# Weighing two batches of the second feed-forward on VectorE, and placing the last layer's table load by hand

### What does this kernel compute?

```python
def _L2_ffn_ref(x, w_gate, w_up, w_down, ln_weight):      # weights (1024,256), (1024,256), (256,1024)
    h = silu(bit_linear(x, w_gate)) * bit_linear(x, w_up)
    h = ln_weight * (h * rsqrt(mean(h * h, -1) + 1e-6))
    return bit_linear(h, w_down)        # rounds each row of h to 8-bit steps of its largest absolute value
def _L3_ffn_ref(x, w_gate_up, w_down):  # 2*704 and 704 wide, rows rounded in the same way
    xq = _ste(x); gate, up = split(xq @ _ste(w_gate_up).T)
    return _ste(silu(gate) * up) @ _ste(w_down).T
x = x + tanh(g_ffn[2]) * _L2_ffn_ref(_layernorm(x), ...)
x = x + tanh(g_xattn[3]) * _L3_xattn_ref(_layernorm(x), ...)
x = x + tanh(g_ffn[3]) * _L3_ffn_ref(_layernorm(x), ...)
```

### What was edited?

GpSimd weighs batches 0 to 5 and no longer 6 and 7, and its wait for VectorE's roundings goes. VectorE rounds batches 2 to 5, then begins the updates; after the update of batch 1 it weighs and rounds batch 6, after that of batch 2 batch 7. ScalarE loads the Silu table by an instruction of its own ahead of the rounding of the last layer's first half. TensorE gets one and then three unread products ahead of the transposes of the second half.

```diff
--- before.py
+++ after.py
@@ -759,14 +759,12 @@
                 pool.wait_ge(f2_amax, PAIRS * (h + 1))
                 nc.gpsimd.tensor_tensor(AMH[:, half], AMS[:, half], HALF[:, half], ALU.pow).then_inc(f2_rms, 1)
 
-            for b in range(B):
-                if b == B - 2:
-                    rms(0)
-                    pool.wait_ge(f2_scaled, 1)
-                    rms(1)
-                    pool.wait_ge(f2_rounded[1], PAIRS)
+            for b in range(B - 2):
                 pool.wait_ge(f2_sq, b + 2)
                 nc.gpsimd.tensor_tensor(H2[:, b, :], H2[:, b, :], LNW[:], ALU.mult).then_inc(f2_weighted, 1)
+            rms(0)
+            pool.wait_ge(f2_scaled, 1)
+            rms(1)
 
             rstd(6)
             rstd_offset(7, 0, 1)
@@ -1146,6 +1144,7 @@
                     nc.scalar.activation(QT[:, :, 2 * j * P:(2 * j + 2) * P].rearrange("p k (b t) -> p k b t", b=2),
                                          ps[:, bank + j % 2, :].rearrange("p (b k t) -> p k b t", b=2, k=KC), ACT.Copy, bias=-MAGIC).then_inc(lnT_done, 1)
 
+            nc.scalar.preload_act_table_set("silu_and_others")
             round_ln7(0)
             integers_l7(FIRST_HALF, 2)
             for b in range(PAIRS, B):
@@ -1664,11 +1663,21 @@
             round_h2(2)
             round_h2(3)
             scale_h2(1)
-            for b in range(PAIRS, B):
+            for b in range(PAIRS, B - 2):
                 round_h2(b)
+
+            def weigh_and_round(b):
+
+                dve.wait_ge(f2_sq, b + 2)
+                dve.wait_ge(f2_weighted, b)
+                nc.vector.tensor_tensor(H2[:, b, :], H2[:, b, :], LNW[:], ALU.mult).then_inc(f2_weighted, 1)
+                round_h2(b)
+
             for b in range(B):
                 dve.wait_ge(f2_down, b + 1)
                 update(5, b, ps[:, F2_DOWN[b % 4], 0:C], DSC[:, b:b + 1])
+                if b in (1, 2):
+                    weigh_and_round(B - 3 + b)
                 if b == B - 2:
                     layer_norm(6, halves=(0,))
             last_moments(6)
@@ -2249,6 +2258,8 @@
                                                         WGUT[:, k, n0 + c0:n0 + c1], start=k == 0, stop=k == KC - 1)
                         last.then_inc(done, 1)
                 if b == 1:
+                    keep_busy(4, f3_up_scaled, 1, 1)
+                    keep_busy(4, l7_scales, 2, 3)
                     transpose_ln(7, SECOND_HALF, 6, rounded, 2 * B)
                 if b == B:
                     keep_busy(0, f3_gate_scaled, B)
```

### Where does the old version spend its time?

One profiled execution on the slowest core, in us unless ns is written; L12 is line 12 of the kernel. 1 busy time (PEld: TensorE's weight loads), 2 busy tenths in 40 slices (PEclk: granted clock), 3 DMA queues, 4 the chain that ended last, 5 costly groups with the idle time before them and its releaser, 6 DMA issues.

```text
span 686.1 us, 10118 instructions
## 1 busy us (share of the span) xinstructions
PE 614.6 (90%) x3398; PEld 438.1 (64%) x3398; DVE 498.1 (73%) x880; ACT 341.2 (50%) x551; POOL 299.0 (44%) x263
## 2 busy tenths in 40 slices
PE   4998998998889999999999999997998676699786
PEld 3556765555567888888888888883555432567553
DVE  6998767998585565657575756557889689753796
ACT  3864354888433333333333333322676647624584
POOL 4001323333435666656666656643333348510164
PEclk9999999999999999999999999999999999999999
DMA  8810004400306343343333343002000000000001
GB/s 290 312 67 32 0 1 136 200 1 3 107 9 214 120 151 117 127 130 107 130 107 133 123 145 126 32 1 73 20 2 1 1 1 1 0 1 0 1 16 47
DMA packets 26937, 52.90 MB, mean 77 GB/s; under 512 B 3106, under 2 KB 15732, under 8 KB 26516
## 3 DMA queue, kind: packets, MB, share of 16 engines
q1 hardware_dynamic: 26900, 52.43, 22.3%
HBM read 49.66 MB, written 2.76 MB: 76 GB/s over the span
## 4 chain that ended last, share of the span: by engine, by line
PE 51%; DVE 12%; ACT 7%; issue 3%; POOL 2%; ACTq 0%; POOLq 0%; DVEq 0%
PE ps L2029 25%; PE ps L2038 12%; PE ps L1929 2%; ACT EX L947 2%; ACT PT L943 1%; PE ps L1770 1%; DVE T L1716 1%; PE ps L2140 1%; PE ps L2180 1%; PE ps L2192 1%; PE ps L2229 1%; DVE SQW L1648 1%; POOL X L632 1%; PE ps L1782 1%; PE ps L2212 1%
## 5 line engine op out<-in xcount | busy, mean ns | idle before, releaser
L732 POOL TENSOR_TENSOR HE<-HE,CE 128x512 f32<-128x512 f32 x64 | 103.4, 1617 | 102.8 <-DVE HE L1494 96.3
L973 ACT ACTIVATE SGE<-ps 128x512 f32<-128x512 f32 x68 | 40.7, 598 | 156.9 <-PE ps L2029 156.9
L1494 DVE TENSOR_TENSOR HE<-SGE,ps 128x512 f32<-128x512 f32 x68 | 46.4, 682 | 82.2 <-ACT SGE L973 82.1
L2029 PE MATMUL ps<-LH,WH 128*128 128x512 f32 x272 | 83.9, 390 | 0.0
L2029 PE MATMUL ps<-LL,WH 128*128 128x512 f32 x272 | 83.8, 389 | 0.0
L2029 PE MATMUL ps<-LH,WL 128*128 128x512 f32 x272 | 83.7, 389 | 0.0
L1500 DVE TENSOR_TENSOR HLE<-HE,HHE 128x512 fp32r<-128x512 f32 x64 | 50.9, 795 | 16.9 <-ACT HHE L980 16.9
L2029 PEld LDWEIGHTS ps<-LL,WH 128*128 128x128 f32 x272 | 51.1, 188 | 10.7
L2029 PEld LDWEIGHTS ps<-LH,WL 128*128 128x128 f32 x272 | 51.0, 188 | 10.6
L2029 PEld LDWEIGHTS ps<-LH,WH 128*128 128x128 f32 x272 | 51.0, 188 | 10.6
L735 POOL TENSOR_TENSOR WL<-RAWE,WH 128x768 fp32r<-128x768 f32 x30 | 56.8, 1894 | 0.0
(11 more groups left out here) (330 smaller groups left out, 1281.4 us busy)
## 6 DMA issues: line engine op xcount, KB each, us to landing
CE<-comb SPq DMA_DIRECT2D x32, 512.0 KB, 3.9
RAWE<-in_moe SPq DMA_DIRECT2D x34, 384.0 KB, 4.3
W2F<-in_w SPq DMA_DIRECT2D x1, 3072.0 KB, 13.8
W2S<-in_w SPq DMA_DIRECT2D x8, 384.0 KB, 4.5
RAWGU<-in_wgu SPq DMA_DIRECT2D x1, 1408.0 KB, 6.3
X<-in_x SPq DMA_DIRECT2D x2, 512.0 KB, 4.0
CTXT<-in_ctxT SPq DMA_DIRECT2D x1, 1024.0 KB, 5.1
CTX<-in_ctx SPq DMA_DIRECT2D x1, 1024.0 KB, 8.6
```

The source lines that it names most:

```text
L732: nc.gpsimd.tensor_tensor(HE[:, g], HE[:, g], CE[:, slot, g * NB:(g + 1) * NB], ALU.mult).then_inc(ce_done, 1)
L973: nc.scalar.activation(SGE[:, q], ps[:, 2 * q, :], ACT.Silu).then_inc(silu_done, 1)
L1494: nc.vector.tensor_tensor(HE[:, q], SGE[:, q], ps[:, 2 * q + 1, :], ALU.mult).then_inc(up_done, 1)
L2029: last = nc.tensor.matmul(ps[:, 2 * q + m, :], w[:, slot, (2 * m + k) * P:(2 * m + k + 1) * P], x[:, k, g * NB:(g + 1) * NB], start=n == 0 ...
```

### How fast was the old version?

| what | value |
|---|---|
| median of 3 runs | 687.51 us |
| profiled execution, its own time | 687.78 us |
| its span in the profile | 686.1 us |
| busy: TensorE, VectorE, ScalarE, GpSimd | 614.6, 498.1, 341.2, 299.0 us |
| an update of x with its statistics, in series (starts 601.78 and 602.56) | 0.78 us apart |
| VectorE's roundings of batches 4 and 5 (from 592.56) | 1.42 us |
| last layer: ScalarE's rounding of the second half begins | 653.13 us |
| first down products (two batches) end | 591.72 us |
| eight transposes of one batch; eight down products of one batch | 1.04 us; 1.04 us |
| granted clock of TensorE, 598 to 603, 603 to 608, 608 to 642 us | 0.80, 0.86, 1.00 |
| the same, 648 to 652, 652 to 656, 656 to 660, 660 to 686.1 us | 1.00, 0.95, 0.62, 1.00 |

### Faster or slower?

About level: a run takes 0.29% less time than it did.

| | before | after |
|---|---|---|
| median of 13 runs each | 686.90 us | 685.61 us |
| lowest and highest | 686.16 to 690.23 | 684.40 to 687.56 |
| ratio of the runs, 95% interval | | 0.9971 (0.9958 to 0.9985) |
| profiled execution, its own time | 687.78 us | 687.01 us |
| its span | 686.1 us | 685.3 us |

What follows compares the result with a forecast made beforehand. VectorE, held up by GpSimd, was taken to bound the second feed-forward. Gains of 3.5 there, 0.2 to 0.3 from the table load and some 1.0 from the clock, together 4.8 us, gave 682.7 us, range 681.0 to 684.9.

Steps and rivals of the forecast that it cites:

- the feed-forward: Second feed-forward: updates begin at about 594.0 once VectorE weighs batches 6 and 7, next normalization at 604.0; 3.5 us gained.
- the table load: Last layer: the 1.28 us load moves into ScalarE's idle time; scales limit the second rounding, so 0.2 to 0.3 us gained.
- the clock in the last layer: Last layer, 656 to 660 us: added products fill TensorE's idle time and mostly avoid the low clock; some 1.0 us gained.
- The six transposes at 1.51 us against 0.87: Last layer: six transposes took 1.51 us at low clock, 0.87 later; basis for some 1.0 us gained.
- strongest way to a slower time: VectorE weighs at GpSimd's 2.33 us, TensorE's next fp32 products run at lower clock: about 689 us; slower given 0.03.

### Why the forecast had the direction right and the size wrong

The forecast was 682.7 us, 4.8 below the first median (687.51 us of three runs): 3.5 from the feed-forward, 0.2 to 0.3 from the table load, about 1.0 from the clock in the last layer. Measured were 685.61 against 686.90 us, a gain of 1.3 us by the medians and of 2.0 by the ratio. The main cause of the gain is that VectorE weighs batches 6 and 7 itself and so begins its updates of x earlier: from its rounding of batch 4 (rounding 4) to the next normalization it took 11.1 us and not 15.0. The main cause of the shortfall that the runs show is the last layer, which cost 0.6 us where 1.3 us were to be gained; another 1 us or so stays open.

**The feed-forward: the gain came, a little larger, and in part through the clock.** It was said that VectorE is the last link there, that GpSimd's weighing of batches 6 and 7 and a rounding held up by it keep the updates from beginning, and that VectorE at 1.22 us for a weighing is through 3.5 us earlier. The weighings took 1.2 us, the six roundings 0.75 us each where one had taken 2.82, and the stretch from rounding 4 to the next normalization fell from 14.96 us to between 11.07 and 11.09 in all four traces that have the new order: 3.9 us. Of these 3.9 us, 1.7 are also had when TensorE alone is kept busy in the gap where it waited for the first update, with everything else as before (13.23 us): behind that gap TensorE had run at the 1.2 GHz level. The prediction gave all of its 3.5 us to VectorE's order and had no term for this clock. The Trainium skill's "GPSIMD Engine Reference", section "Key points", names contention of GpSimd with VectorE instructions in a 2-port performance mode. The trace agrees for the rounding (2.82 us beside GpSimd's weighing, 0.75 alone).

**The last layer: this step failed.** The prediction took the early table load to be worth 0.2 to 0.3 us and the clock about 1.0. The layer cost 0.6 us instead (0.7 us up to ScalarE's second rounding, 0.1 gained behind it). The load itself did leave the chain. But it had been holding back the first Silu, and with it GpSimd's product of the first batch. Once the load was gone, that product ran from 650.56 to 652.23 us and lay over VectorE's scale step of four numbers a row, which took 1.04 us in place of 0.17 and releases ScalarE's second rounding. With the last layer's part of the change alone the same collision cost 0.70 us up to that rounding; with the whole change and one wait more on GpSimd, which keeps the product behind the scales, the step took 0.17 us and the rounding came 0.86 us earlier, all of which reached the end of the trace. Against the kernel before that is 0.15 us, so the size that the prediction gave to the load (0.2 to 0.3 us) was about right, and the term that it left out, the meeting of the two engines, was the larger one. I had looked at what the load delays and asked what comes sooner for ScalarE, not what GpSimd would then do and whom it would meet. The trace of the kernel before had the sign already, in the second feed-forward: a VectorE step of four numbers a row took 1.27 us where it began beside one of GpSimd's weighings, and 0.17 us where it stood alone.

```profile
578.45 2.35 POOL L769 TENSOR_TENSOR H<-H,LNW 128x1024 f32<-128x1024 f32 x1 [0.68 <-ACT ps L1068]
...
579.55 1.27 DVE L1624 TENSOR_SCALAR SSQ<-SSQ 128x4 f32<-128x4 f32 x1
...
588.73 0.17 DVE L1624 TENSOR_SCALAR SSQ<-SSQ 128x4 f32<-128x4 f32 x1
```

The 1.0 us for the clock was wrong as well. The clock did stay at full level from 655 to 660 us, where it had been 0.66, but the chain there hardly runs over TensorE: after the second rounding come TensorE's eight transposes, which had the full clock before and after (1.46 and 1.45 us), then ScalarE's copies of them and its Silu, GpSimd's product and VectorE's reduction, which waited 0.66 us for that product. From the second rounding to the end it was 32.79 us against 32.93, a gain of 0.14. The six transposes at 1.51 us against 0.87, on which the forecast rested, were a true difference off the chain. The four traces with the added products all had 32.79 us there; the four without had 32.90 to 34.09. In two of these the low stretch began 0.5 and 0.7 us behind the second rounding instead of 2.5 us and slowed the eight transposes to 1.97 us, and VectorE's second reduction came 6.0 us behind the rounding instead of 5.5, so the added products are worth up to 0.5 us in such executions. The rest of the 34.09 us stays unexplained.

**The sum.** -3.9 + 0.7 - 0.1 = -3.3 us by stretches, which is 0.9952. The ratio was 0.9971 (0.9958 to 0.9985) in the first measurement and 0.9965 (0.9944 to 0.9986) when the same kernel was measured again. So the forecast's 4.8 us miss 1.9 us in the last layer and are 0.4 too low in the feed-forward. Between the stretches' 3.3 us and the ratio's 2.0 to 2.4 there is still about 1 us, and its cause isn't shown.

One candidate is chance. The part ahead of the feed-forward, which no kernel here changed, took from 592.4 to 596.0 us in eight traces, and the same program differed there by 2.7 us between two executions, with the clock at 0.51 or 1.00 from 204 to 211 us. The three traces that began rounding 4 at 595.1 us or later all have the new order, so a small systematic shift of that part isn't excluded. But the fourth trace of the new order began it at 592.4, earlier than any of the old order (592.6 to 594.4).

The spans of all executions, most of them without a trace, point to another candidate. Take from each span the time from rounding 4 to the end that the trace of its kernel shows (93.5 us before the change). Then rounding 4 would have begun ahead of 592.0 us in 28 of 70 executions of the kernel before, in none of the 47 with the new order, and in none of the 10 of the kernel before with TensorE kept busy in the gap; with only the last layer's part of the change, which leaves that gap as it was, in 4 of 10. It would have begun at 594.5 us or later in 21 of the 70 and in 16 of the 47, about as often. The early group fits executions in which the low stretch behind the gap didn't fall, so that the feed-forward took some 13.2 us and not 15.0 without any change. As an estimate, 28 of 70 times 1.7 us is 0.7 us of the missing 1 us. No trace caught such an execution, so this too is argued and not shown.

The forecast's strongest way to a slower time, VectorE weighing as slowly as GpSimd and TensorE losing its clock in the next fp32 products, didn't come: 1.2 us against 2.36, and a granted clock of 1.00 in those products.

### What carries over to other kernels?

When an instruction leaves a chain, follow what starts earlier on every engine, above all on GpSimd, and look which short VectorE step it will now lie over; one wait that kept the two apart was worth 0.86 us here, more than the early table load (0.15 us). A TensorE that waited 2.6 us cost twice here, by the wait and by the low clock behind it in all three traces with that gap, and products with no reader gave back 1.7 us of it. But a slow TensorE is worth mending only where the chain runs over it.

### What did the runs show of the hardware that was not expected?

A VectorE step of 128x4 elements took as long as what was left of a GpSimd product that ran beside it (0.17 us alone, 1.04 to 1.05 us in three traces with the overlap, each ending within 0.03 us of the product; 1.27 us in the feed-forward of the kernel before, ending 0.02 us behind GpSimd's weighing). In the same stretch of the last layer VectorE's reduction of 1024 elements a row took 1.21 us beside the start of that product and 1.21 us in the trace where the product came only behind it, so not every VectorE instruction is held. Nor was a step of one number a row: it took 0.15 us in the middle of a GpSimd product of the kernel before.

```profile
658.82 1.68 POOL L779 TENSOR_TENSOR H<-S,T 128x704 f32<-128x704 f32 x1 [0.22 <-DVE T L1716]
...
659.56 0.15 DVE L1745 TENSOR_SCALAR DEQH<-AMH 128x1 f32<-128x1 f32 x1
```

The Trainium skill's "VectorE: DVE Perf Modes", section "Mode 2×_2P — use both read ports for one tensor", says that an fp32 tensor_scalar with one tensor takes both read ports and so doubles its rate, which a tensor_tensor can't. The trace agrees: the rounding of 128x1024 took 0.75 us, the weighing of the same tile 1.21, and what was held (the rounding, the steps of 128x4) was a tensor_scalar each time. Why the tensor_scalar of 128x1 wasn't held, no run here shows.

One kernel, unedited, reached the same rounding 2.7 us apart in two executions (595.10 and 592.36 us). 2.0 us of this arose between 198 and 222 us, where the clock stood at 0.51 for 7 us in the one and at full level in the other.
